# A graph layer with a two-table gather: the first pass takes the first halves of two passes, eight of its sums run inside the last table block, and the rest stand in front of the banks

**Profiler page.** The page is one execution under the profiler, slowest core; times in us unless marked ns, Lnnn a source line. Parts: engine busy times, 40 slices in busy tenths (PEclk is TensorE's granted clock), DMA queues, the critical chain, the costliest instruction groups (busy, mean ns, idle before and its releaser), DMA issues.

```text
span 5035.4 us, 73586 instructions
## 1 busy us (share of the span) xinstructions
PE 4206.7 (84%) x13090; PEld 2333.9 (46%) x13090; DVE 3069.2 (61%) x8419; ACT 2249.0 (45%) x5149; POOL 3201.2 (64%) x3338
## 2 busy tenths in 40 slices
PE   8999998777777777878887688888888888888885
PEld 4444444444444444444444345555555555555553
DVE  8999986665666667777543454444444444444445
ACT  2444444444444444435444444444444444444441
POOL 0000026777777777777777777777777777777772
PEclk9999999999999999999899777777777777777776
DMA  6433354444444444445544533333333333333334
GB/s 219 184 150 150 150 191 143 152 153 153 154 147 151 157 160 156 150 156 161 170 161 155 143 105 105 105 105 105 105 105 104 105 105 104 105 105 104 105 104 86
DMA packets 222446, 683.07 MB, mean 136 GB/s; under 512 B 59557, under 2 KB 90339, under 8 KB 197146
## 3 DMA queue, kind: packets, MB, share of 16 engines
q0 software_dynamic: 159264, 435.11, 30.3%
q1 hardware_dynamic: 59610, 243.74, 12.4%
q10 hardware_dynamic: 3456, 3.15, 0.2%
HBM read 467.22 MB, written 220.83 MB: 137 GB/s over the span
## 4 chain that ended last, share of the span: by engine, by line
PE 39%; DMA 21%; POOL 18%; issue 10%; DVE 8%; DVEq 2%; POOLq 1%; ACT 1%; SPq 0%; ACTq 0%
PE bank L1341 18%; PE bank L1401 16%; POOL g_mem L412 15%; DMA g_mem<-table_f,rows_i 12%; DMA stage<-table_b,rows_i 5%; DVE acc_mem L976 3%; POOL stage L412 3%; DMA g_mem<-table_b,rows_i 3%; PE bank L1483 2%; PE bank L1476 2%; DMA w_mem<-table_b,rows_i 1%; DVE h_mem L772 1%; ACT oh_mem L473 1%; DVEq L966 1%; DVEq L1045 1%
## 5 line engine op out<-in xcount | busy, mean ns | idle before, releaser
L976 DVE TENSOR_TENSOR acc_mem<-bank,acc_mem 128x257 f32 x3318 | 1410.8, 425 | 1804.0 <-PE bank L1401 1314.7
L1401 PE MATMUL bank<-g_mem,oh_mem 128*128 128x257 f32 x4984 | 1909.9, 493 | 571.0 <-DMA g_mem<-table_f,rows_i 306.4
L412 POOL DMA_INDIRECT g_mem<-table_f,rows_i x1659 | 1610.3, 971 | 1137.9 <-issue 861.5
L1401 PEld LDWEIGHTS bank<-g_mem,oh_mem 128*128 128x128 f32 x4984 | 971.0, 227 | 1615.3 <-DVE acc_mem L976 790.7
L1341 PE MATMUL bank<-w_mem,xts 128*128 128x512 f32 x3136 | 1454.3, 604 | 14.5 <-ACT stage L490 13.3
L473 ACT ACTIVATE oh_mem<-iota_f,loc_f 128x128 f32<-128x128 f32 x3315 | 988.2, 388 | 606.3 <-DVE loc_f L937 606.3
L490 ACT ACTIVATE stage<-bank 128x512 f32<-128x512 f32 x784 | 461.4, 594 | 1280.7 <-PE bank L1341 1268.5
L412 POOL DMA_INDIRECT g_mem<-table_b,rows_i x833 | 807.0, 969 | 254.2 <-issue 194.1
L1341 PEld LDWEIGHTS bank<-w_mem,xts 128*128 128x128 f32 x3136 | 597.0, 194 | 582.3 <-issue 543.0
L412 POOL DMA_INDIRECT stage<-table_b,rows_i x730 | 690.6, 946 | 222.4 <-issue 150.8
L1401 PE MATMUL bank<-stage,oh_mem 128*128 128x257 f32 x1460 | 470.6, 418 | 110.1 <-DMA stage<-table_b,rows_i 56.5
(11 more groups left out here) (238 smaller groups left out, 1889.2 us busy)
## 6 DMA issues: line engine op xcount, KB each, us to landing
table_f<-stage SPq DMA_DIRECT2D x98, 1024.0 KB, 3.8
table_b<-stage SPq DMA_DIRECT2D x98, 1024.0 KB, 4.4
g_mem<-table_f,rows_i POOLq DMA_INDIRECT x1659, 2.8
g_mem<-table_b,rows_i POOLq DMA_INDIRECT x833, 2.7
stage<-table_b,rows_i POOLq DMA_INDIRECT x730, 2.7
w_mem<-in_wf SPq DMA_DIRECT2D x4, 1024.0 KB, 9.8
w_mem<-in_wb SPq DMA_DIRECT2D x2, 2048.0 KB, 14.4
h_mem<-in_x SPq DMA_DIRECT2D x2, 1536.0 KB
```

The source lines that it names most:

```text
L412: g.indirect_dma_start(rows[:, s, 0:D], None, table, bass.IndirectOffsetOnAxis(rows_i[:, half, t:t + 1], 0)).then_inc(done, 16)
L976: v.tensor_tensor(to, ring[t % 4][:, 0:D + 1], to, ALU.add).then_inc(S["added"], count)
L1401: te.matmul(ring[t % 4][:, 0:D + 1], onehot[:, half, s, :], rows[:, at, :], start=True, stop=True).then_inc(S["mm_done"], count)
```

**Old kernel.**

- median of 3 runs: 5037.65 us (5033.76 to 5039.13)
- the profiled execution, its own time: 5037.52 us
- its span in the trace: 5035.4 us
- PE busy: 4206.7 us (84%)
- DVE busy: 3069.2 us (61%)
- ACT busy: 2249.0 us (45%)
- POOL busy: 3201.2 us (64%)
- chain that ended last: PE 39%, DMA 21%, POOL 18%, issue 10%, DVE 8%
- 3318 additions of a bank (L976): 425 ns each
- 1659 gathers from `table_f` (L412): 971 ns of POOL each, 2.8 us to landing
- 784 evictions to `stage` (L490): 594 ns each
- two loads of `in_wb`: 2048 KB each, 14.4 us to landing

**Computes.**

```python
def _L0_gnn_ref(feat, Wf, Wb, loop_weight, forward_bias, backward_bias, self_bias, src, dst, etypes, ...):
    norm_f = _inv_degree(dst, n)[dst]
    m_forward = _typed_pass(feat, Wf, forward_bias, src, dst, etypes, norm_f, n)
    norm_b = _inv_degree(src, n)[src]
    m_backward = _typed_pass(feat, Wb, backward_bias, dst, src, etypes, norm_b, n)
    s = feat @ loop_weight
    s = s + s + self_bias
    return s + m_forward + m_backward
def _typed_pass(feat, W, bias, src_idx, dst_idx, etypes, norm_per_edge, n):
    proj = jnp.einsum('ni,rio->rno', feat, W)
    m = proj[etypes, src_idx] + bias
    m = m * norm_per_edge[:, None]
    return segment_sum(m, dst_idx, num_segments=n)
x = x + _L0_gnn_ref(_layernorm(x, axis=-1), ...)
x = x + _L0_ffn_ref(_layernorm(x, axis=-1)[None], ...)[0]
```

**Patch.**

- `stage_half`: the second half of pass 0 takes tiles 34 to 50 (the first half of pass 1), and the first half of pass 1 takes tiles 17 to 33 (the second half of pass 0). All of pass 0 thus reads lower parts of `table_f`. VectorE computes a second bound, how many table blocks must be stored, and GpSimd waits for that many and not for all 49 before the second 17 gathers.
- The first eight sums of pass 0, and the matrix products of the ranking of the blocks, stand between the banks of the last forward block. VectorE finishes the ranking before its first addition, and no longer after tile 25.
- The other 26 sums of pass 0 all stand before the eight banks of the first `table_b` block; before, 26 sums stood there and eight between the banks.
- ScalarE builds the one-hots of the first half of pass 1 before it evicts those banks, and no longer after the fifth of them.

```diff
@@ -57,7 +57,7 @@
     ENDING = (E + NB * PADS) // P - (PASSES - 1) * TILES
     assert HALF < ENDING <= TILES
     SENTINEL = TOP | (NB << 24) | (PAD_ROW << LANE_OF_BLOCK)
-    FIRST_SUMS = 26
+    EARLY_SUMS = 8
     PB = R * D // 512
     PARTS = 21
     ROW_STAGES = LANE_BITS * (LANE_BITS + 1) // 2 + 1
@@ -420,9 +420,14 @@
             for a in range(2):
                 pool.wait_ge(stored[a], needed)
             gather(table_f, 0, False, halves=(0,))
+            pool.wait_ge(S["first_rows"], 2)
+            pool.sem_inc(S["gather_go"], 1)
+            needed = pool.value_load(blk_i[0:1, 1, HALF + 1:HALF + 2], min_val=16, max_val=16 * NB)
+            for a in range(2):
+                pool.wait_ge(stored[a], needed)
+            gather(table_f, 0, False, halves=(1,))
             for a in range(2):
                 pool.wait_ge(stored[a], NB * 16)
-            gather(table_f, 0, False, halves=(1,))
             with pool.Fori(1, PASSES - 1) as i:
                 gather(table_f, i, False)
             gather(table_f, PASSES - 1, False, tiles=ENDING)
@@ -475,10 +480,12 @@
                 both = onehot[:, half, :, :].rearrange("p s n -> p (s n)")
                 a_.activation(both, both, ACT.Relu, scale=-1.0, bias=1.0).then_inc(S["onehots_ready"], 1)
 
-            def project_out(n, following, odd, i=None, slot=None, between=None):
+            def project_out(n, following, odd, i=None, slot=None, between=None, hots_first=False):
 
                 if following is not None:
                     norm_block(following, n + 1, slot)
+                if hots_first:
+                    one_hots(i + 1, 0)
                 for k in range(PB):
                     half, at = k // (PB // 2), k % (PB // 2) * 512
                     if k == TURN_AT and following is not None:
@@ -490,7 +497,7 @@
                     a_.activation(stage[:, half, at:at + 512], pj[k % 2][:, :], ACT.Copy).then_inc(S["proj_out"], 1)
                     if between is not None:
                         between(k)
-                    if i is not None and k == 4 and following is not None:
+                    if i is not None and k == 4 and following is not None and not hots_first:
                         one_hots(i + 1, 0)
                 if i is not None and following is None:
                     one_hots(i + 1, 0)
@@ -528,7 +535,9 @@
             project_out(NB - 2, NB - 1, 1, between=first_one_hots)
             project_out(NB - 1, 0, (NB - 1) % 2)
             one_hots(0, 1)
-            project_pairs(0, RING, NB)
+            project_out(NB, 1, NB % 2, 0, hots_first=True)
+            project_out(NB + 1, 2, (1 + NB) % 2, 1)
+            project_pairs(2, RING, NB)
 
             def project_ring(i, a):
 
@@ -918,11 +927,14 @@
             for q in range(4):
                 copy_keys(0, q, bank[q])
             dve.wait_ge(S["keys_copied"], 4)
-
+            dve.sem_inc(S["added"], 4)
 
             def stage_half(i, half, wait):
 
-                kt = keys[:, bass.ds(i * TILES + half * HALF, HALF)]
+                at = i * TILES + half * HALF
+                if isinstance(i, int) and i + half == 1:
+                    at = TILES if half else HALF
+                kt = keys[:, bass.ds(at, HALF)]
                 v.tensor_scalar(rows_i[:, half, 0:HALF], kt, LANE_OF_BLOCK, (1 << ROW_BITS) - 1,
                                 ALU.logical_shift_right, ALU.bitwise_and).then_inc(S["cmp_ready"], 1)
                 v.tensor_scalar(loc_i[:, half, 0:HALF], kt, P - 1, None, ALU.bitwise_and).then_inc(S["cmp_ready"], 1)
@@ -943,6 +955,15 @@
             link(v.tensor_scalar(blk_i[0:1, 0, HALF + 1:HALF + 2], blk_i[0:1, 0, HALF:HALF + 1], 16.0, None, ALU.mult))
             dve.sem_inc(S["first_rows"], 1)
             stage_half(0, 1, 5)
+            more = blk_i[0:1, 1, HALF:HALF + 2]
+            link(v.tensor_scalar(more[:, 0:1], keys[0:1, TILES + HALF:TILES + HALF + 1], 11 + LANE_OF_BLOCK, (64 << 6) - 1,
+                                 ALU.logical_shift_right, ALU.bitwise_and),
+                 v.tensor_scalar(more[:, 1:2], keys[0:1, TILES:TILES + 1], 11 + LANE_OF_BLOCK, 63 << 6,
+                                 ALU.logical_shift_right, ALU.bitwise_and))
+            link(v.tensor_tensor(more[:, 0:1], more[:, 0:1], more[:, 1:2], ALU.subtract))
+            link(v.tensor_scalar(more[:, 0:1], more[:, 0:1], float(NB - 1), 1.0, ALU.min, ALU.add))
+            link(v.tensor_scalar(more[:, 1:2], more[:, 0:1], 16.0, None, ALU.mult))
+            dve.sem_inc(S["first_rows"], 1)
             for n in range(2 * EARLY_FIRST, 2 * ROW_EARLY):
                 row_half(n, skeys[:, 1, :])
 
@@ -953,8 +974,6 @@
             cur = held[:, 0, :]
             ready()
             link(v.memset(acc_mem[:, :], 0.0))
-
-            dve.sem_inc(S["added"], 4)
 
             def load_blocks(i, half, ranks=0):
 
@@ -1061,14 +1080,13 @@
             dve.wait_ge(S["bias_in"], (KC + 6) * 16)
             link(v.tensor_scalar(thr[:, 2:3], small_i[:, 0:1], float(LAST), None, ALU.is_lt))
             prepare_ranks()
+            rank_blocks()
 
             for i in range(ROW_PASSES):
                 def sort_rows(t):
                     n = 2 * ROW_EARLY + i * ROW_SHARE + t // 3
                     if t % 3 == 1 and t < 3 * ROW_SHARE and n < 2 * ROW_STAGES:
                         row_half(n, held[:, 0, :])
-                    if i == 0 and t == FIRST_SUMS - 1:
-                        rank_blocks()
 
                 add_tiles(i, sort_rows, i)
 
@@ -1381,7 +1399,7 @@
             pe.wait_ge(S["sorted_ready"], 1)
             for q in range(4):
                 turn_keys(0, skeys[:, 0, :], q, bank[q])
-            for n in range(NB - 3, NB):
+            for n in range(NB - 3, NB - 1):
                 project(n, n % 2)
 
             def sum_tile(i, t, backward=False, count=1):
@@ -1400,21 +1418,25 @@
                     pe.wait_ge(gathered_late[s], 16 * i - 16 * PASSES + 16)
                 te.matmul(ring[t % 4][:, 0:D + 1], onehot[:, half, s, :], rows[:, at, :], start=True, stop=True).then_inc(S["mm_done"], count)
 
+            def last_between(k):
+
+                for t in range(k, k + 1) if k < 4 else range(2 * k - 8, 2 * k - 6) if k > 5 else ():
+                    sum_tile(0, t)
+                if k == 4:
+                    pe.wait_ge(S["rank_ready"], 1)
+                    te.matmul(ps_rank[0:NB, 0:2 * NB], lt[0:NB, :], has[0:NB, :, :].rearrange("p a b -> p (a b)"),
+                              start=True, stop=True).then_inc(S["rank_done"], 1)
+                if k == 5:
+                    pe.wait_ge(S["rank_ready"], 2)
+                    for j in range(4):
+                        last = te.matmul(ps_rank[0:1, j * NB:(j + 1) * NB], rank_sb[0:NB, j:j + 1], inv[0:NB, :], start=True, stop=True)
+                    last.then_inc(S["rank_done"], 1)
+
+            project(NB - 1, (NB - 1) % 2, last_between)
+            pe.wait_ge(S["rank_ready"], 3)
             pe.wait_ge(S["loop_in"], KC * 16)
 
-            def send_ranks():
-
-                pe.wait_ge(S["rank_ready"], 1)
-                te.matmul(ps_rank[0:NB, 0:2 * NB], lt[0:NB, :], has[0:NB, :, :].rearrange("p a b -> p (a b)"),
-                          start=True, stop=True).then_inc(S["rank_done"], 1)
-                pe.wait_ge(S["rank_ready"], 2)
-                for j in range(4):
-                    last = te.matmul(ps_rank[0:1, j * NB:(j + 1) * NB], rank_sb[0:NB, j:j + 1], inv[0:NB, :], start=True, stop=True)
-                last.then_inc(S["rank_done"], 1)
-                pe.wait_ge(S["rank_ready"], 3)
-                pe.wait_ge(S["wb_in"], KC * 16)
-
-            def forward_pass(i, odd, turn_next, between=4, tiles=TILES, ahead=2, after=None):
+            def forward_pass(i, odd, turn_next, between=4, tiles=TILES, ahead=2, done=0):
 
                 n = i + NB
                 pe.wait_ge(S["xt_ready"], n + 2)
@@ -1423,10 +1445,10 @@
                 for c in range(KC):
                     last = te.matmul(ps_s[:, 0:D], xts[:, odd, c, :], loop_sb[:, c, :], start=c == 0, stop=c == KC - 1)
                 last.then_inc(S["self_done"], 1)
-                for t in range(ahead):
+                for t in range(done, ahead):
                     sum_tile(i, t)
-                if after is not None:
-                    after()
+                if ahead == TILES:
+                    pe.wait_ge(S["wb_in"], KC * 16)
                 for k in range(PB):
                     if k == TURN_AT and turn_next:
                         turn_block(n + 1, 1 - odd)
@@ -1436,7 +1458,7 @@
                 for t in range(ahead + between * PB, tiles):
                     sum_tile(i, t, count=TILES - t if t == tiles - 1 else 1)
 
-            forward_pass(0, NB % 2, True, 1, ahead=FIRST_SUMS, after=send_ranks)
+            forward_pass(0, NB % 2, True, 0, ahead=TILES, done=EARLY_SUMS)
             forward_pass(1, (1 + NB) % 2, True)
             with pe.Fori(1, SORTED // 2) as j:
```

**Forecast.** GpSimd's gathers were taken to set the pace after the first table. Their long run starting 10 us earlier, less about 0.5 us for a slow first bank, gave 5037.7 minus 9.5, so 5028 us, range 5020 to 5036.

**Outcome.** The edit hardly moved the run time (-0.19%).

| | before | after |
|---|---|---|
| median of 20 runs each | 5036.73 us (5030.01 to 5039.13) | 5027.24 us (5023.91 to 5029.90) |
| the profiled execution, its own time | 5037.52 us | 5024.57 us |
| its span | 5035.4 us | 5022.7 us |

The ratio of after to before is 0.9981, with a 95% interval of 0.9975 to 0.9986: the change gains 9.5 us, 0.19%.

The account below looks back on a forecast made before the run.

Parts of the forecast that it names:

- GpSimd sets the pace of the passes, and a lead at their start is kept: From the first table's end: 314 gathers in 400 us, one per 1.27 us, set the pace; later passes shift rigidly.
- The early sums buy little, since VectorE makes its first addition no earlier (estimate 733 us): Last table block: eight early sums of about 0.43 us buy little; VectorE, also ranking, first adds at 733 us, before 732.02.
- Tile 33 at 765.5 us, banks' end at 780 us, long run from 781.5 us: First backward block: eight banks at 1.8 us follow tile 33; the long gather run starts 10 us earlier, before at 791.6.
- What stood in the way before: Behind tile 25: ranking at 760.74 us, projection from 763.85 us with eight sums woven in and a wait for the one-hots.
- A slow first bank takes back 0.5 us: First backward block: a slow first bank, 3.78 us for one bank before, takes back about 0.5 us of the 10 us.
- The way to the other side: Backward weights' load starts 5 us later, lands after 775 us; with the last block stalled on ranking, time about 5042 us.

**Why the prediction was right in its time, and where its steps missed.**

The forecast was 5028 us, from a gain of 9.5 us; measured were 5027.24 us and 9.5 us. The main cause of the gain is the place of ScalarE's one-hots. With them alone moved ahead of the evictions of the first backward block, the kernel before took 5033.42 us against 5038.88 us, and the stage from that block's first bank to the next pass's first sum shrank from 26.3 to 19.9 us; 5.2 us of that are the edit's, and 1.2 us are slow banks at the stage's start that were less slow in that execution. With them alone put back in the changed kernel, the stage grew from 14.8 to 21.3 us, 6.5 us, and the time was 5034.60 us.

The unbroken run of gathers begins with the 52nd gather, the first that waits for a sum of pass 1. It came 8.9 us earlier than before, so 2.4 to 3.7 us are left for the ranking, the order of the last sums and the early parts together. The early parts, gathers and sums ahead of time, are small in it: kept alone they took 5037.55 us against 5037.54 us, with that gather 1.8 us earlier. The table has all traces side by side. "Sort" is when VectorE starts to copy the sorted keys, which differs between executions of the same sort; times are in us. Each gain is against the kernel before on the same chip, and those of the variants are known to about 4.5 us only. The last column compares the five kernels that keep the early sums, whose additions hang on the sort; in the other three they wait for TensorE's last forward bank.

| kernel | gain by medians | sort | VectorE's first addition | 52nd gather | sort to gather |
|---|---|---|---|---|---|
| before | | 690.93 | 732.02 | 791.58 | 100.7 |
| the full change | 9.5 | 693.23 | 733.24 | 782.69 | 89.5 |
| full, early gathers and sums undone | 6.9 | 690.40 | 732.24 | 781.53 | 91.1 |
| full, ranking back behind tile 25 | 6.7 | 691.44 | 728.97 | 783.43 | 92.0 |
| full, eight sums back between the banks | 7.3 | 690.73 | 730.75 | 781.61 | 90.9 |
| full, one-hots back behind the fifth bank | 4.3 | 690.28 | 730.34 | 786.26 | 96.0 |
| before, with the early parts alone | 0.0 | 693.05 | 730.57 | 789.82 | 96.8 |
| before, with the one-hots ahead alone | 5.5 | 691.47 | 731.01 | 784.16 | 92.7 |

- **GpSimd sets the pace of the passes, and a lead at their start is kept.** The first half is right: it issues 313 gathers in 400 us (314 before), busy or in its gap of 0.30 us all the time. So what counts is the moment when pass 1 hands back its first slot. The second half was borne out by the pair of traces of before and after, with a lead of 8.9 us at the 52nd gather and 9.1 us at the 1651st, but only there. In the variants the lead over before went from 10.1 to 5.7 us, from 8.2 to 3.5, from 10.0 to 7.4, from 7.4 to 3.7 and from 5.3 to 5.6, and with the early parts alone from 1.8 us ahead to 5.3 us behind. That the first pair kept its lead so closely was in part luck.
- **The early sums buy little, since VectorE makes its first addition no earlier (estimate 733 us).** The number came out, 733.24 us against 732.02 us before, but the reason holds only in part. Where the changed kernel's code up to that addition was kept, it came 40.0 us after the sort in three executions: at 733.24, 730.75 and 730.34 us. In two of the three it was thus 1.3 to 1.7 us earlier than before, and the 733.24 us are a late sort. With the ranking behind tile 25 and the early sums kept, it came 37.5 us after the sort, so the ranking ahead of tile 0 costs 2.5 us there. With no early sums the addition waited for TensorE instead, which the 7.39 us of VectorE's idle time before it show in the kernel before. That the early parts are worth little is right all the same.
- **Tile 33 at 765.5 us, banks' end at 780 us, long run from 781.5 us.** Nearly right: 765.86, 780.35 and 782.69 us. The gather is 1.2 us late because the first sum of pass 1 was issued at 781.21 us and the slot is free only when it is done.
- **What stood in the way before.** Here the step was incomplete. The prediction named the ranking, the eight woven sums and the wait for the one-hots in one breath and priced only the sum of them. Taken apart, the stage of eight banks took 24.9 us before (763.85 to 788.71): 14.0 us of banks, 3.4 us of sums (eight of 0.43), 3.2 us of waiting for ScalarE, and 4.2 us left over. Of these, 2.8 us are slow matmuls behind the wait for the ranking (the first bank alone took 3.78 us) and 1.3 us slow matmuls behind the wait for ScalarE. The ranking put back behind tile 25 cost 2.5 us and the sums woven again 1.4 us, both counted from the sort.
- **A slow first bank takes back 0.5 us.** Wrong. In the changed kernel six banks run in 10.46 us, none slow. The slow banks were a cost of before that the change took away. The 0.5 us and the late gather nearly cancel: the sum had 9.5 us, and the trace shows a lead of 8.9 us, in an execution whose late sort cost about 2 us of it (an estimate: 40.0 us after a sort at 690.93 us, as before, the first addition would stand at 730.9 us). That the medians lie 9.5 us apart as well is in part luck.
- **The way to the other side: the backward weights start 5 us later and land after 775 us.** The first half was right: the load was issued at 735.86 us before and at 741.94 us after, 6.1 us later. The landing was put too late by 14 us. The two halves of the load took up to 19.1 us and were there at about 761 us, 5 us before TensorE came to the banks at 766.39 us. The last forward block waited 0.25 us for the ranking and did not stall on it. With eight sums fewer in front TensorE came at 755.5 us and did wait for the weights, 3.19 us; that danger the order of the sums hides.

The mechanism of the wait is plain in the timeline of ScalarE in the kernel before (start and duration in us, then line, operation and count):

```profile
777.64 5.06 ACT L473 ACTIVATE oh_mem<-iota_f,loc_f 128x128 f32<-128x128 f32 x17
782.74 2.02 ACT L476 ACTIVATE oh_mem<-oh_mem 128x2176 f32<-128x2176 f32 x1
784.66 0.58 ACT L490 ACTIVATE stage<-bank 128x512 f32<-128x512 f32 x1
```

The 18 instructions hold ScalarE for 7.0 us, and TensorE has two banks for projections, so it can finish two more and must then stand. In later passes four sums stand between two banks and fill most of that time (of 13.3 us that evictions held TensorE up in the whole kernel before, 3.2 lie in this one pass); in pass 0 there was one sum or none. The one-hots' indices had been ready since 750.4 us, 27 us earlier. Moved ahead in the kernel before, the one-hots ran from 749.40 us, as soon as their indices were ready in that execution and after ScalarE had been idle for 11.25 us; in the full change they ran from 751.74 us, after 6.38 us of idle time. The Trainium skill, "ScalarE: Activation LUTs", section "What ACT_TABLE_LOAD costs", gives an ACTIVATE with a per-partition bias about 280 ns plus 0.833 ns per column, less about 93 ns of overlap with the next. An estimate from that for 17 of 128 columns is 5.0 us; the trace agrees with 5.06 us.

TensorE's clock adds to each wait. Granted clock (third number from the right) and busy time (the first number behind the stretch's length is TensorE's) in the kernel before, in stretches around the ranking's wait and the wait for ScalarE:

```profile
757.00:762.00 5.00, 0.00 (x0) 0.00 (x0) 4.51 (x18) 0.00 (x0) 3.79 (x4) 0.70 0.35 93
762.00:768.00 6.00, 4.96 (x14) 2.57 (x15) 0.78 (x5) 0.25 (x1) 4.48 (x6) 0.50 0.34 101
...
782.00:790.00 8.00, 4.78 (x11) 2.81 (x11) 1.33 (x7) 4.57 (x8) 1.22 (x2) 0.79 0.15 49
```

And the same engine in the changed kernel, over the sums and the banks:

```profile
751.00:757.00 6.00, 3.29 (x7) 2.15 (x8) 3.79 (x15) 5.23 (x18) 4.52 (x5) 0.72 1.08 347
757.00:762.00 5.00, 3.66 (x12) 1.55 (x11) 4.01 (x12) 1.86 (x1) 3.78 (x5) 1.00 0.84 271
762.00:766.00 4.00, 2.12 (x7) 1.04 (x8) 3.38 (x10) 0.00 (x0) 3.09 (x4) 1.00 0.33 97
766.00:780.00 14.00, 14.00 (x36) 6.48 (x37) 2.54 (x10) 4.46 (x8) 6.21 (x7) 1.00 0.44 149
```

Before, TensorE did nothing from 757 to 762 us, in its wait for the ranking, and in the 6 us behind it the granted clock was 0.50, the level of 1.2 GHz. After, the stretch from 751 to 757 us, in which TensorE had waited 3.29 us for VectorE, was granted 0.72; from 757 us on no wait was longer than 0.97 us, the granted clock was 1.00 (2.4 GHz), and all eight banks ran at that. The Trainium skill, "TensorE: Matmul & The Clock Gate", section "What's actually happening", describes the same gate: an idle array falls to the half rate and activity releases it. The trace agrees. The waits of 5.39 and 3.22 us in the kernel before thus cost themselves and, up to the self loop, 2.8 and 1.3 us of slow matmuls behind them.

What stays open: how the 2.4 to 3.7 us beside the one-hots divide between the ranking's place with its clock loss, the order of the sums and the early parts, which overlap. Counted from the sort, undoing one of them costs 2.5, 1.4 and 1.7 us; the last is rough, since without the early sums the additions wait for TensorE and not for the sort. The intervals of the medians cannot decide it.

**What to carry to other kernels.**

Where one engine sets the pace through a long steady part, price a change at its start by one event, the first step of that engine's unbroken run, and carry the lead forward; here it drifted by up to 7 us between executions, more often down than up. A block of work on an evicting engine that is covered in the steady loop can be exposed in the first pass, where the filler between banks is missing; look for it in the timeline before building early starts, and move it to where its inputs are ready and its engine is idle. Price a wait on TensorE with the slow matmuls behind it, and ask of each early start which engine paces the stage: here VectorE did, so sums ahead of time bought little. And before reading 1 us out of two traces, look for something that differs between executions of the same code, as the end of the sort does here, and count from there.

**What the runs showed of the hardware.**

Runs of the same work drift apart by more than this change gains. The kernel before with the early gathers and sums alone took 5030.44 to 5051.36 us in eleven executions, with a median of 5037.55 us. The longest is the profiled one, 13.8 us behind the profiled execution of the kernel before, and its trace shows most of that in one column, the duration of a gather on GpSimd (minimum/median/maximum ns), first in that kernel and then in the kernel before:

```profile
L412 POOL DMA_INDIRECT g_mem<-table_f,rows_i x1659: 942/949/1540, 700.0 to 2851.6; - x185
L412 POOL DMA_INDIRECT stage<-table_b,rows_i x730: 945/949/960, 2902.2 to 4961.0; - x183
```

```profile
L412 POOL DMA_INDIRECT g_mem<-table_f,rows_i x1659: 940/946/1623, 697.3 to 2846.2; - x185
L412 POOL DMA_INDIRECT stage<-table_b,rows_i x730: 942/946/1077, 2892.8 to 4948.4; - x183
```

The median gather was 3 ns longer, and 3 ns times 3318 gathers is 10 us; GpSimd's busy time, 3210.5 us against 3201.2 us, says 9.3 us. Why the gathers were longer no run shows. The end of the first sort, too, wandered, between 690.3 and 693.2 us, in kernels whose sort was the same.
